# A graph layer in one pass over its matrix: other constants and rules in the planner that fixes the order of the work

## What was changed

The assumed durations of a load become longer. A fetch is placed at the time at which the plan has its raw buffer free, no longer 1.0 us behind that nor bounded by the planned transfers; `mix` is placed 4.0 us behind the fold instead of 0.2 us. The x of a finished strip (`again_x`) is placed by the time of `finish`, behind the store before the last, and stores keep their order. The last block of a session (`s["end"]`) is recorded as the blocks are planned.

```diff
--- before.py
+++ after.py
@@ -24,11 +24,11 @@
 HELP = 3
 
 
-US_PER_MB = {1: 4.2, 2: 3.5, 3: 3.2, 4: 3.0}
-US_LAND = 2.0
+US_PER_MB = {1: 4.9, 2: 3.9, 3: 3.5, 4: 3.3}
+US_LAND = 2.5
 US_BLOCK = 3.45
 US_FOLD, US_MIX, US_DEGREE, US_SCALE = 0.9, 0.9, 0.4, 2.4
-US_FETCH_LAG = 1.0
+US_MIX_LAG = 4.0
 
 
 class Run:
@@ -87,6 +87,7 @@
         run, part, g = None, 0, 0
         started = -1
         finish_at = fetched_at = 0.0
+        stored_at = []
 
         def put(at, *what):
             events.append((at, len(events), what))
@@ -104,7 +105,6 @@
 
         def end_session(i, at):
             s = holder.pop(i)
-            s["end"] = len(self.blocks) - 1
             if not rows_left[i]:
                 s["how"] = "gather"
                 dve_jobs.append((at, 0.7, "gather", s["no"]))
@@ -172,7 +172,7 @@
                         run, part = chosen[1], 0
                 if run is not None:
                     n = len(self.loads)
-                    fetched_at = max(fetched_at, raw_free_at[n % RAW] + US_FETCH_LAG, dma - 5.0)
+                    fetched_at = max(fetched_at, raw_free_at[n % RAW])
                     put(fetched_at, "fetch", n)
                     dma = max(dma, t - step) + US_PER_MB[run.width] * run.width / 4
                     raw_busy[n % RAW] = {k for k, on in (("turn", run.kept), ("sum", run.summed)) if on}
@@ -198,7 +198,7 @@
                     put(t, what, arg)
                     dve = max(dve, t - step) + took
                     if what == "fold":
-                        pe_jobs.append((dve + 0.2, US_MIX, "mix", arg))
+                        pe_jobs.append((dve + US_MIX_LAG, US_MIX, "mix", arg))
                     elif what == "degree":
                         put(dve + 0.2, "scale", arg)
                         ready[arg] = dve + US_SCALE + 0.2
@@ -234,8 +234,10 @@
                         s = self.sessions[arg]
                         bank_free.append((act, s["bank"], s))
                     elif what == "finish":
+                        put(max([t - 4.0] + [at + 0.01 for at in stored_at[-2:-1]]), "again_x", arg)
                         put(act, "add", arg)
-                        put(act + 4.0, "store", arg)
+                        stored_at.append(max([act + 4.0] + stored_at[-1:]))
+                        put(stored_at[-1], "store", arg)
                 elif to_sum:
                     x = to_sum[0]
                     n = x[0]
@@ -259,7 +261,6 @@
                     if what == "mix":
                         dve_jobs.append((pe + 0.2, US_DEGREE, "degree", arg))
                     else:
-                        put(pe - 5.0, "again_x", arg)
                         act_jobs.append((pe + 0.2, 1.9, "finish", arg))
                 elif able:
                     x = able[0]
@@ -274,6 +275,7 @@
                         self.sessions.append(s)
                         holder[i] = s
                     s = holder[i]
+                    s["end"] = len(self.blocks)
                     put(t, "block", len(self.blocks))
                     home = r.homes[c - r.first]
                     self.blocks.append((r, c, s, home))
```

## What the kernel has to compute

```python
x: (8192, 128) f32;  adj: (8192, 8192) f32;  W: (128, 128) f32
h = jnp.maximum(_layernorm(x, axis=-1), 0.0)
A_hat = adj + jnp.eye(adj.shape[0], dtype=adj.dtype)
d_inv_sqrt = jnp.sum(A_hat, axis=1) ** (-0.5)
A_norm = d_inv_sqrt[:, None] * A_hat * d_inv_sqrt[None, :]
support = h @ W.T
out = A_norm @ support
return x + jax.nn.relu(out)
```

## The kernel as it stood

| | before |
|---|---|
| device time, median of 3 | 1378.51 us (1374.01 to 1378.53) |
| profiled execution, its own time | 1378.94 us |
| its span | 1377.1 us |
| TensorE matmuls (PE), busy | 979.8 us (71%) |
| VectorE (DVE), busy | 655.4 us (48%) |
| ScalarE (ACT), busy | 735.5 us (53%) |
| GpSimd (POOL), busy | 129.4 us (9%) |
| read from memory, written | 358.68 MB, 4.19 MB |

### Profiler output for the unedited kernel

The page is one execution under the profiler, slowest core; times in us unless marked ns, Lnnn a source line. Parts: engine busy times, 40 slices in busy tenths (PEclk is TensorE's granted clock), DMA queues, the critical chain, the costliest instruction groups (busy, mean ns, idle before and its releaser), DMA issues. The chain is left out here.

```text
span 1377.1 us, 12645 instructions
## 1 busy us (share of the span) xinstructions
PE 979.8 (71%) x2305; PEld 432.6 (31%) x2305; DVE 655.4 (48%) x982; ACT 735.5 (53%) x2470; POOL 129.4 (9%) x343
## 2 busy tenths in 40 slices
PE   0014054755858788698787867977859999989987
PEld 0001021322323333243333323423324444444443
DVE  0303314363343654666555535545646566675630
ACT  6877887877878887787685445556520000000001
POOL 0101101011010110110110101001001000000001
PEclk9956576878779899899998988988979999999999
DMA  9999999999999999998999698999989999999951
GB/s 276 335 316 272 297 278 295 336 316 261 307 283 289 335 338 290 255 309 228 287 312 229 157 224 193 228 221 208 222 219 256 259 301 290 285 307 285 279 134 54
DMA packets 251359, 363.79 MB, mean 264 GB/s; under 512 B 27920, under 2 KB 107920, under 8 KB 251280
## 3 DMA queue, kind: packets, MB, share of 16 engines
q1 hardware_dynamic: 134928, 185.72, 50.8%
q10 hardware_dynamic: 116352, 177.26, 47.2%
HBM read 358.68 MB, written 4.19 MB: 263 GB/s over the span
## 5 line engine op out<-in xcount | busy, mean ns | idle before, releaser
L711 PE MATMUL acc<-pool,S 128*128 128x512 f32 x2048 | 959.2, 631 | 252.7 <-DVE pool L615 213.1
L615 DVE STREAM_TRANSPOSE pool<-raw 128x512 f32<-128x512 f32 (+3 forms) x760 | 615.5, 866 | 532.0 <-POOL raw L512 219.3
L569 ACT ACTIVATE junk<-raw 128x512 bf16<-128x512 f32 (+3 forms) x1164 | 657.9, 566 | 283.7 <-DMA raw<-adj 172.9
L711 PEld LDWEIGHTS acc<-pool,S 128*128 128x128 f32 x2048 | 412.0, 204 | 777.8 <-issue 737.1
L569 ACT ACTIVATION_READ_ACCUMULATOR junk<-raw 128x1 f32 x1164 | 217.1, 186 | 0.0
L589 ACT ACTIVATE fin<-aux,factor 128x128 f32<-128x128 f32 x64 | 18.3, 368 | 340.7 <-PE aux L732 233.6
L512 POOL TENSOR_TENSOR raw<-raw,ident 128x32 f32<-128x32 f32 x256 | 56.2, 251 | 620.6 <-DMA raw<-adj 620.6
L722 PE MATMUL fold<-near_sum,same_row 128*32 128x4 f32 x128 | 4.1, 189 | 115.6 <-DVE near_sum L654 115.6
L722 PEld LDWEIGHTS fold<-near_sum,same_row 128*32 128x32 f32 x128 | 2.7, 117 | 128.1 <-DVE near_sum L654 125.1
L528 POOL TENSOR_TENSOR factor<-degree,minus_half 128x4 f32<-128x4 f32 x16 | 16.3, 1018 | 229.9 <-DVE degree L660 162.3
L732 PE MATMUL aux<-wT,total 128*128 128x128 f32 x128 | 20.7, 313 | 20.1 <-DVE total L681 14.2
(11 more groups left out here) (20 smaller groups left out, 25.4 us busy)
## 6 DMA issues: line engine op xcount, KB each, us to landing
raw<-adj SPq DMA_DIRECT2D x560, 256.0 KB, 8.8
raw<-adj ACTq DMA_DIRECT2D x560, 256.0 KB, 9.5
raw<-adj SPq DMA_DIRECT2D x72, 192.0 KB, 7.8
raw<-adj ACTq DMA_DIRECT2D x72, 192.0 KB, 9.1
raw<-adj SPq DMA_DIRECT2D x72, 128.0 KB, 6.0
raw<-adj ACTq DMA_DIRECT2D x72, 128.0 KB, 6.8
raw<-adj SPq DMA_DIRECT2D x72, 64.0 KB, 4.1
raw<-adj ACTq DMA_DIRECT2D x72, 64.0 KB, 4.6
```

Of the source, the lines that this page charges most:

```text
L569: nc.scalar.activation(junk[:, sums % 2, 0:run.width * P], rows_of(n)[:, u], ACT.Copy, accum_out=to).then_inc(act_summed, 1)
L615: last = nc.vector.transpose(to, of)
L711: last = nc.tensor.matmul(acc[s["bank"]][:], S[:, j, t, :], pool_t[:, SUB * home + t].rearrange("p m r -> p (m r)"), start=k == s["begin"] ...
```

## Measured

Change in run time: +2.5%.

| | before | after |
|---|---|---|
| device time, median of 4 | 1376.26 us (1371.4 to 1378.53) | 1410.3 us (1404.05 to 1416.77) |
| ratio, 95% interval | | 1.0253 (1.0186 to 1.0319) |
| profiled execution, its own time and span | 1378.94, 1377.1 us | 1415.2, 1413.4 us |
| ScalarE busy | 735.5 us | 735.1 us |
| VectorE busy | 655.4 us | 651.2 us |

What follows compares the result with a forecast made beforehand. The prediction took in-order waits that hold the load stream as the bound, chiefly coupling in 800 to 1000 us. Gains of 15, 8 and 5 us sum to 28: 1378.5 - 28 = 1350 us, range 1312 to 1390.

Steps and rivals of the forecast that it cites:

- The fetch rule: Issues lose 1.0 us of planned lag behind a buffer's release; only ScalarE's half of each load gains, estimated at 8 us.
- The stretch: 800 to 1000 us, loads at 215 and 217 GB/s: claimed limited by coupling between SyncE's queue, transposes and TensorE's pool slots.
- The other side: Issues at release park ScalarE behind late transposes, later scale factors hold back blocks: 25 us more, 1404 us; slower 0.22.
- Matmul fold 4.0 us later: TensorE's waits before its fold matmuls: of four, about 3.8 us each go, 15 us gained on the path.
- Assumed loads nearer to the measured ones: Planned loads, 3.0 us per MB, were faster than any window's 3.5; the change plans 3.3; no separate gain given.
- Firmer order of the x loads and stores: SyncE's 79 us of waits for additions late in the run cost little, TensorE being nearly full: 5 us gained.

## Afterwards

### Why the prediction was wrong

The forecast was 1350 us, a gain of 28; measured were 1410.3 us, a loss of 34 (2.5%).

**The main cause.** The new fetch rule places a load's issues at the moment at which its raw buffer comes free. On SyncE, which computes nothing, that did no harm: with SyncE's issues alone moved there, the kernel before took 1373.7 us for some 1376. ScalarE issues the other half of every load between its row sums, and there the issue now stands directly behind the sum that it waits for. ScalarE stops for that sum, issues two transfers (0.85 us), and starts the next sum 1.01 us late, where before the issue went out under a running sum. ScalarE's idle time behind its own sums in the first 600 us rose from 28.0 to 105.4 us (its waits for data gave 48.0 us of that back), and the loads there fell from 298 to 270 GB/s. With ScalarE's issues alone held back by two sums, and every other instruction stream left as it was, the changed kernel took 1334.9 us: against two sums back, these places cost 75 us. Part of that was open before the change too: the kernel before, with ScalarE's issues alone evened out at two sums, took 1346.4 us, some 31 less. The opposite move in the kernel before, 78 more of ScalarE's issues put directly behind their sum and nothing else, took it from about 1377 to 1402.9 us.

**The fetch rule was booked as a gain of 8 us.** This is the step that failed, in its sign. The prediction reasoned that the rule takes 1.0 us of planned lag from ScalarE's half of each load. No row stood behind the 8 us, and that lag was no loss: it held most issues two or more sums back. With 122 waits of ScalarE for itself in the first 600 us, up to 1.0 us each, where there had been 69 of up to 0.7 us, the term is a loss: with the fetch rule alone the kernel took 1392.9 us, and putting the old rule back into the changed kernel took 1410.3 to 1364.7 us.

**The stretch.** The prediction looked for the time in 800 to 1000 us, where the loads were slowest (215 and 217 GB/s), and took the first 600 us as flowing. The slow stretch became faster (241 and 225 GB/s); the loss came in the first 600 us, where ScalarE was 78% busy (470.4 of 600 us) and summed nearly every load.

**The other side was named at the right place, with another mechanism.** It said that issues at the release would park ScalarE behind late transposes and, with later scale factors, cost 25 us: 1404 us. ScalarE was parked, but behind its own sums: over the whole run its sums waited 132.6 us for sums of its own, and none is listed as waiting for a transpose. Late in the run its scaling of finished strips did wait for transposes, 182.4 us against 28.7 before, but all its idle time before that work stayed the same (334.9 us, after 340.7), and with the issues two sums back, at 1334.9 us, these waits were 203.0 us: they cost nothing that shows. That 1404 lies near the measured 1410.3 us is luck.

**Matmul fold 4.0 us later, booked as 15 us gained.** It spared nothing. TensorE's wait for VectorE's fold in 600 to 1066 us went from 39.4 to 35.7 us, and in the first 600 us from 85.7 to 129.5; with the earlier place put back into the changed kernel they are 38.6 and 130.2 us. The fold itself came as late as before: VectorE waited 60.0 us for its last sums before, and 35.2 + 24.0 us after, now partly at the first of the fold's two reductions. With the old fetch rule, adding the later mix to the longer loads went from 1357.9 to 1364.7 us; with ScalarE two sums later it made 1335.3 into 1334.9 us.

**Assumed loads nearer to the measured ones.** The prediction saw that the plan's loads were too fast, and gave this no term. With the order rules for x loads, stores and session ends, which do nothing alone (1379.1 us), they brought 20 us under the old fetch rule (1357.9 us). Under the new rule they cost 25 us (1395.5 to 1420.5 us): in that plan 175 issues, not 119, stand behind their own sum with nothing in between. The wait of ScalarE for itself as listed does not show it (95.2 and 95.4 us in the first 600 us). But counted in the traces, whatever ended them, the idle times of ScalarE that hold both issues of a load grew from 93 (104.3 us) to 125 (137.2 us) there, and its work fell from 439.7 to 425.1 us. With ScalarE's issues alone moved two sums back the 25 us are gone: 1335.1 us with the old loads, 1335.3 us with the longer ones. A gain of the plan thus became a loss through the rule beside it.

**Firmer order of the x loads and stores, booked as 5 us.** Nothing: with these rules alone the kernel took 1379.1 us, ratio 1.0012 (0.9986 to 1.0038). SyncE's waits for the additions late in the run stayed at 81.5 us, after 79.0.

**Open.** Under the new fetch rule the later mix costs 17 us beside the old loads (1395.5 to 1412.3 us) and gives 10 back beside the longer ones (1420.5 to 1410.3 us). The count of ScalarE's issues behind their own sum is 119 in both of the first pair, and so nearly is that of the idle times of the first 600 us that hold both issues of a load (93 and 95), so the 17 us do not look like the main cause again; the run that would tell, old loads and later mix with the issues two sums back, was not made. The later mix also changes the order in which runs are loaded (48 to 52 of the 388 loads stand elsewhere; with the early mix the longer loads alone move none); what in that costs the 17 us was not settled. The 10 us beside the longer loads do lie in the places of ScalarE's issues: with these two sums back it is 1335.3 and 1334.9 us.

### What to carry to other kernels

Where an engine both computes and issues transfers in one ordered stream, an issue is not free to stand as early as possible: put one or two further instructions between it and the work that it waits for, so that the wait is over and the issue goes out under running work. Here two sums of 0.6 us were best, one left half of the pause, and with three ScalarE waited longer for data (110.2 us for 95.6); two sums in front, with SyncE's half at the release, gave 1335 us, 3% below the kernel that the change started from. An assumed constant of a planner can be brought nearer to the chip and still lose, if another rule turns the better plan into stalls; try the parts apart.

### What the runs showed of the hardware that was not expected

The pause itself: the listed waits show an engine waiting for its own instructions (159 times, 132.6 us in the run of the changed kernel). The Trainium skill, "DMA: Bandwidth & Descriptors", section "Anatomy of one DMA — SWDGE (gpsimd) path", says of DMAs that a semaphore wait happens on the issuing sequencer before dispatch; the timeline agrees, with 1.01 us in which ScalarE ran nothing.

Two issuing engines moved more than one. With all transfers issued from SyncE the rate was 224 GB/s and hardly varied, at a DMA share of 1.07; with half of them from ScalarE's queue it reached 302 GB/s at a share of 1.01. An issue on SyncE in 200 to 600 us took 0.69 us in the median (ns, minimum, median and maximum; first line) against 0.43 before (second line):

```profile
L443 SPq DMA_DIRECT2D raw<-adj x405: 311/691/2911, 199.9 to 598.6; - x135
```

```profile
L441 SPq DMA_DIRECT2D raw<-adj x267: 311/429/1187, 200.0 to 599.8; - x134
```

The Trainium skill, "DMA: Bandwidth & Descriptors", section "Issuing engines are not separate DMA queues", says that initiating on several engines saves only the sequencer's time, usually small beside the DMA. Here the difference is 1677 us against 1335 to 1410 us, and the measurement decides for transfers like these, 32 partitions with four pieces of 2 KB each. A transfer of 256 KB landed 15.0 us after its issue in the median, against 8.8 us before, at a lower rate: the transfers stood in line behind the issue. What held them there, no run here tells. The DMA share, over 1.0 at both rates, does not tell the two apart; the GB/s column does.
